# The loop of a long cross-attention: the split of each later pair's negative maximum on GpSimd, the output rows in three batches, and the value-output products behind the loop

## The edit

GpSimd takes over the four operations that split the negative maximum of pairs 1 to 7; VectorE keeps the reduction itself and all of pair 0. VectorE copies the row of the maximum after the third chunk of the next pair instead of the fourth. The output rows (a small product, a reciprocal and a masked multiplication) are made for pairs 0 to 3, 4 to 6 and 7 together, where they were made for every pair. The eight products of the value and output weights, made between the groups of the last pair before, come behind the loop in the place of eight matmuls on zeros, and ScalarE copies their results where VectorE did. The fillers between the first pair's chunks (value projections) come two chunks later. The query's bf16 parts are masked first and split then; one filler's subtraction on VectorE moves behind the variance of an earlier normalisation. Some semaphores are also renamed or shared.

```diff
+ROW_BATCHES = [(0, 4), (4, 7), (7, 8)]
...
@ GpSimd, behind the split of the keys
+            for hp in range(1, PAIRS):
+                b = hp % 2
+                gp.wait_ge(ready("nm_max"), hp)
+                if hp >= 2:
+                    gp.wait_ge(ready("nm_row_ps"), hp - 1)
+                gp.tensor_copy(nmp[:, b, 0:1], nm[:, b, 0:1]).then_inc(ready("nm_split"), 1)
+                gp.wait_ge(ready("nm_split"), 3 * hp - 2)
+                gp.tensor_tensor(out=nm[:, b, 1:2], in0=nm[:, b, 0:1], in1=nmp[:, b, 0:1], op=ALU.subtract).then_inc(ready("nm_split"), 1)
+                gp.wait_ge(ready("nm_split"), 3 * hp - 1)
+                gp.tensor_copy(nmp[:, b, 1:2], nm[:, b, 1:2]).then_inc(ready("nm_split"), 1)
+                gp.wait_ge(ready("nm_split"), 3 * hp)
+                gp.tensor_tensor(out=nmp[:, b, 2:3], in0=nm[:, b, 1:2], in1=nmp[:, b, 1:2], op=ALU.subtract)\
+                    .then_inc(ready("nm_parts"), 1)
...
@ TensorE
             def turn_max(hp):
                 pe.wait_ge(ready("nm_parts"), hp + 1)
                 if hp >= 2:
-                    pe.wait_ge(ready("o_rows"), hp - 1)
+                    pe.wait_ge(ready("o_acc"), hp - 1)
+                if hp == ROW_BATCHES[0][1] + 1:
+                    pe.wait_ge(ready("o_rows"), 1)
...
-            def output_rows(hp):
-                pe.wait_ge(ready("o_acc"), hp + 1)
-                pe.matmul(PS[:, 6 + hp % 2, 128:145], oacc[:, hp, :], co("sumsel"), start=True, stop=True).then_inc(ready("o_rows_ps"), 1)
+            def output_rows(n):
+                a, b = ROW_BATCHES[n]
+                pe.wait_ge(ready("o_acc"), b)
+                for i, hp in enumerate(range(a, b)):
+                    mm = pe.matmul(PS[:, 6 + (b - 1) % 2, 128 + 17 * i:145 + 17 * i], oacc[:, hp, :], co("sumsel"), start=True, stop=True)
+                mm.then_inc(ready("o_rows_ps"), 1)
...
             def value_output_weights(h):
                 if h == 0:
                     pe.wait_ge(ready("wattn_in"), 64)
-                    pe.wait_ge(ready("part_max"), NC * PAIRS)
-                pe.matmul(PS[:, h % 2, (h // 2) * 128:(h // 2) * 128 + 128], WAVT[:, h * 128:h * 128 + 128],
+                pe.matmul(PS[:, 2 + h % 2, (h // 2) * 128:(h // 2) * 128 + 128], WAVT[:, h * 128:h * 128 + 128],
                           WAO[:, h * 128:h * 128 + 128], start=True, stop=True).then_inc(ready("wvo_ps"), 1)
...
                 max_scores(0, n)
-                if n % 2 == 0 and n < 12:
-                    fill(f"m{n // 2}")
+                if n % 2 == 0 and n >= 2:
+                    fill(f"m{n // 2 - 1}")
...
-                    if g == ROWS_AT and hp >= 1:
-                        output_rows(hp - 1)
-                    if g == TURN_AT and hp + 1 < PAIRS:
-                        turn_max(hp + 1)
+                    if g == ROWS_AT:
+                        for n, (_, b) in enumerate(ROW_BATCHES):
+                            if b == hp:
+                                output_rows(n)
                     if g in VALUES_AT:
                         for k in range(*VALUES_AT[g]):
                             if NC * hp + k >= 0:
                                 probs_values(*divmod(NC * hp + k, NC))
-                    if hp == PAIRS - 1 and 1 <= g <= H1:
-                        value_output_weights(g - 1)
+                    if g == TURN_AT and hp + 1 < PAIRS:
+                        turn_max(hp + 1)
             for g in range(8, NC):
                 probs_values(PAIRS - 1, g)
-            pe.wait_ge(ready("wvo"), 2)
+            pe.wait_ge(ready("part_max"), NC * PAIRS)
             keep_clock(1, 3)
-            output_rows(PAIRS - 1)
+            output_rows(2)
...
-            keep_clock(8, 3)
+            for h in range(H1):
+                value_output_weights(h)
             transpose_xn(pe, 4)
-            keep_clock(1, 3)
+            keep_clock(1, 6)
...
@ ScalarE, behind the exponentials
+            for e in range(2):
+                ac.wait_ge(ready("wvo_ps"), H1 - 1 + e)
+                ac.activation(WVO[:, e * 512:e * 512 + 512], PS[:, 2 + e, :], ACT.Copy).then_inc(ready("wvo"), 1)
...
@ VectorE
+            normalise(ve, 1, between=lambda: fill("a1"))
...
-            ve.tensor_copy(q1p[:, 0, :], PS[:, 0, 0:T]).then_inc(chain, one())
-            settle()
-            ve.tensor_tensor(out=q1r[:, 0, :], in0=PS[:, 0, 0:T], in1=q1p[:, 0, :], op=ALU.subtract).then_inc(chain, one())
-            settle()
-            ve.tensor_copy(q1p[:, 1, :], q1r[:, 0, :]).then_inc(chain, one())
-            settle()
-            ve.tensor_tensor(out=q1p[:, 2, :], in0=q1r[:, 0, :], in1=q1p[:, 1, :], op=ALU.subtract).then_inc(chain, one())
-            settle()
-            for part in range(3):
-                ve.tensor_tensor(out=q1m[:, part, :].rearrange("p (a t) -> p a t", a=2), in0=bcast(q1p[:, part, :], 2),
-                                 in1=co("qmask").rearrange("p (a t) -> p a t", a=2), op=ALU.mult).then_inc(ready("q1_masked"), 1)
+            ve.tensor_tensor(out=q1f[:, 0, :].rearrange("p (a t) -> p a t", a=2), in0=bcast(PS[:, 0, 0:T], 2),
+                             in1=co("qmask").rearrange("p (a t) -> p a t", a=2), op=ALU.mult).then_inc(chain, one())
+            settle()
+            ve.tensor_copy(q1m[:, 0, :], q1f[:, 0, :]).then_inc(ready("q1_masked"), 1)
+            ve.wait_ge(ready("q1_masked"), 1)
+            ve.tensor_tensor(out=q1f[:, 1, :], in0=q1f[:, 0, :], in1=q1m[:, 0, :], op=ALU.subtract).then_inc(chain, one())
+            settle()
+            ve.tensor_copy(q1m[:, 1, :], q1f[:, 1, :]).then_inc(ready("q1_masked"), 1)
+            ve.wait_ge(ready("q1_masked"), 2)
+            ve.tensor_tensor(out=q1m[:, 2, :], in0=q1f[:, 1, :], in1=q1m[:, 1, :], op=ALU.subtract).then_inc(ready("q1_masked"), 1)
...
-            def output_rows(hp):
-                ve.wait_ge(ready("o_rows_ps"), hp + 1)
-                ve.reciprocal(col[:, 40:41], PS[:, 6 + hp % 2, 144:145]).then_inc(chain, one())
+            def output_rows(n):
+                a, b = ROW_BATCHES[n]
+                rows = PS[:, 6 + (b - 1) % 2, 128:128 + 17 * (b - a)].rearrange("p (n c) -> p n c", c=17)
+                o = on1[:, a * 16:b * 16].rearrange("p (n c) -> p n c", c=16)
+                ve.wait_ge(ready("o_rows_ps"), n + 1)
+                ve.reciprocal(col[:, 40:40 + b - a], rows[:, :, 16]).then_inc(chain, one())
                 settle()
-                ve.scalar_tensor_tensor(out=on1[:, hp * 16:hp * 16 + 16], in0=PS[:, 6 + hp % 2, 128:144], scalar=col[:, 40:41],
-                                        in1=co("h2mask"), op0=ALU.mult, op1=ALU.mult).then_inc(ready("o_rows"), 1)
+                if b - a == 1:
+                    ve.scalar_tensor_tensor(out=on1[:, a * 16:b * 16], in0=rows[:, 0, 0:16], scalar=col[:, 40:41],
+                                            in1=co("h2mask"), op0=ALU.mult, op1=ALU.mult).then_inc(ready("o_rows"), 1)
+                    return
+                ve.tensor_tensor(out=o, in0=rows[:, :, 0:16], in1=col[:, 40:40 + b - a].unsqueeze(2).to_broadcast([128, b - a, 16]),
+                                 op=ALU.mult).then_inc(chain, one())
+                settle()
+                ve.tensor_tensor(out=o, in0=o, in1=bcast(co("h2mask"), b - a), op=ALU.mult).then_inc(ready("o_rows"), 1)
             for hp in range(PAIRS):
                 b = hp % 2
...
                     k = NC * hp + n
                     ve.wait_ge(ready("max_scores"), k + 1)
                     ve.tensor_reduce(mx1[:, b, n:n + 1], PS[:, k % MAX_BANKS, 0:w], X, ALU.max).then_inc(ready("part_max"), 1)
-                    if n == 0 and hp >= 3:
-                        output_rows(hp - 3)
-                    if n == 3 and hp >= 2:
+                    if n == 0 and hp == ROW_BATCHES[0][1] + 2:
+                        output_rows(0)
+                    if n == 2 and hp >= 2:
                         max_row(hp - 1)
                     if n == 8 and hp >= 2:
                         keep_output(hp - 2)
                 ve.wait_ge(ready("part_max"), NC * (hp + 1))
+                if hp >= 1:
+                    if hp >= 2:
+                        ve.wait_ge(ready("nm_parts"), hp - 1)
+                    ve.tensor_reduce(nm[:, b, 0:1], mx1[:, b, :], X, ALU.max, negate=True).then_inc(ready("nm_max"), 1)
+                    continue
                 ve.tensor_reduce(nm[:, b, 0:1], mx1[:, b, :], X, ALU.max, negate=True).then_inc(chain, one())
                 settle()
                 ve.tensor_copy(nmp[:, b, 0:1], nm[:, b, 0:1]).then_inc(chain, one())
...
                 settle()
                 ve.tensor_tensor(out=nmp[:, b, 2:3], in0=nm[:, b, 1:2], in1=nmp[:, b, 1:2], op=ALU.subtract)\
                     .then_inc(ready("nm_parts"), 1)
-                if hp == 0:
-                    max_row(0)
-            output_rows(PAIRS - 3)
+                max_row(0)
             max_row(PAIRS - 1)
             keep_output(PAIRS - 2)
```

(40 more changed lines are left out.)

## What the kernel has to compute

```
q = (ln(x) @ Wq).reshape(64, 16, 8)                 # 64 tokens
k, v = split(ctx @ Wkv)                             # 6272 rows, 16 heads of 8
scores = q . k + rel_bias[buckets]                  # 16 x 64 x 6272
attn = softmax(scores)                              # over the 6272 keys
x = x + (attn @ v) @ Wo
x = x + self_attention(ln(x))                       # needs WAV * WAO of 8 heads
x = x + moe(ln(x))
```

## Where the time went without the edit

| what | value |
|---|---|
| time, median of 3 runs | 201.87 us (201.72 to 202.18) |
| profiled execution: its own time | 202.17 us |
| profiled execution: span | 200.3 us |
| TensorE busy | 186.8 us (93%) |
| VectorE busy | 136.0 us (68%) |
| ScalarE busy | 97.8 us (49%) |
| GpSimd busy | 26.2 us (13%) |
| granted TensorE clock, mean | 1.0 of full speed |

### Profiler output for the unedited kernel

How to read it: one execution, slowest core, us unless ns; L and a number is a source line. 1 busy time by engine, 2 the same in 40 slices (tenths; PEclk the granted TensorE clock), 3 DMA queues, 4 the chain that set the end, 5 groups by cost and what they waited for, 6 DMA issues and landing times.

```text
span 200.3 us, 5481 instructions
## 1 busy us (share of the span) xinstructions
PE 186.8 (93%) x2264; PEld 120.2 (60%) x2264; DVE 136.0 (68%) x378; ACT 97.8 (49%) x203; POOL 26.2 (13%) x38
## 2 busy tenths in 40 slices
PE   7998999989989899999999999999999998988993
PEld 2465864334648587466858676767677863344372
DVE  1588546867645559899898989898983134764931
ACT  3246205565544465267565656566668550200940
POOL 2170011747542100000000000000000001201000
PEclk9999999999999999999999999999999999999999
DMA  6999999175957667767986159950000000000000
GB/s 216 417 322 290 373 429 389 24 229 195 259 225 180 235 175 206 207 171 241 371 216 186 52 152 305 422 244 3 2 3 3 0 3 0 0 3 0 0 3 7
DMA packets 15288, 33.84 MB, mean 169 GB/s; under 512 B 2064, under 2 KB 8528, under 8 KB 14481
## 3 DMA queue, kind: packets, MB, share of 16 engines
q1 hardware_dynamic: 15120, 33.37, 51.5%
q10 hardware_dynamic: 144, 0.13, 0.3%
HBM read 28.64 MB, written 4.85 MB: 167 GB/s over the span
## 4 chain that ended last, share of the span: by engine, by line
PE 58%; DVE 26%; issue 7%; ACT 6%; POOL 1%; POOLq 0%; DVEq 0%; ACTq 0%
DVE mx L1306 11%; PE PS L728 9%; PE PS L712 8%; PE PS L685 6%; PE PS L462 5%; PE PS L457 4%; PE PS L422 4%; PE PS L516 3%; PE PS L864 2%; DVE cols L1090 2%; PE PS L504 1%; PE PS L744 1%; DVE bias_tiles L1050 1%; ACT ctxN L999 1%; PE PS L615 1%
## 5 line engine op out<-in xcount | busy, mean ns | idle before, releaser
L977 ACT ACTIVATE f<-PS 128x512 f32<-128x512 f32 (+1 forms) x104 | 52.9, 574 | 31.8 <-PE PS L712 30.9
L1306 DVE TENSOR_REDUCE mx<-PS 128x1 f32<-128x512 f32 (+1 forms) x104 | 62.9, 653 | 7.3 <-PE PS L685 6.2
L422 PE MATMUL PS<-zeros 128*128 128x512 bf16 x93 | 27.6, 411 | 1.1 <-POOL ones_row L349 1.1
L728 PE MATMUL PS<-f,v_ones 128*17 128x128 f32 x784 | 27.5, 274 | 0.1
L728 PEld LDWEIGHTS PS<-f,v_ones 128*17 128x17 f32 x784 | 20.2, 97 | 4.8 <-issue 3.2
L712 PE MATMUL PS<-q_stacked,k_parts 99*128 99x128 bf16 x196 | 19.6, 219 | 1.2 <-DVE q_stacked L1286 0.9
L712 PE MATMUL PS<-q_stacked,ctxN 99*128 99x128 bf16 x196 | 19.7, 219 | 0.9 <-DVE q_stacked L1286 0.6
L337 POOL TENSOR_TENSOR rstd<-vareps,first_sb 64x1 f32<-64x1 f32 x6 | 3.3, 546 | 121.0 <-DVE vareps L402 111.8
L685 PE MATMUL PS<-k_parts,q_stacked 96*128 96x512 bf16 (+1 forms) x52 | 18.8, 369 | 0.0
L685 PE MATMUL PS<-ctxN,q_stacked 96*128 96x512 bf16 (+1 forms) x52 | 18.0, 369 | 0.6 <-DVE mx L1306 0.2
L712 PEld LDWEIGHTS PS<-q_stacked,ctxN 99*128 99x128 bf16 x196 | 13.4, 97 | 7.4 <-issue 2.7
(11 more groups left out here) (287 smaller groups left out, 260.0 us busy)
## 6 DMA issues: line engine op xcount, KB each, us to landing
f<-f_dram SPq DMA_DIRECT2D x2, 2048.0 KB, 13.8
ctxT<-ctx_t_dram SPq DMA_DIRECT2D x5, 512.0 KB, 7.1
ctxN<-ctx_n_dram SPq DMA_DIRECT2D x5, 512.0 KB, 7.3
ctxT<-up_dram SPq DMA_DIRECT2D x2, 1024.0 KB, 7.8
scratch<-down_dram SPq DMA_DIRECT2D x2, 1024.0 KB, 9.3
k_rows<-k_parts SPq DMA_DIRECT2D x3, 640.0 KB, 6.2
k_parts<-k_rows SPq DMA_DIRECT2D x12, 144.0 KB
k_rows<-k_parts SPq DMA_DIRECT2D x3, 512.0 KB, 6.2
```

Source lines behind the costliest of these rows:

```text
L422: pe.matmul(PS[:, bank, :], zeros[:, :], zeros[:, :].unsqueeze(1).to_broadcast([128, 4, 128]), start=True, stop=True)
L728: mm = pe.matmul(PS[32 * i:32 * i + 17, 6 + hp % 2, 0:128], VX[:, 4 * g + i, hp, :], Pr[:, k % PROB_SLOTS, i * 128:i * 128 + 128], start=( ...
L977: ac.activation(Pr[:, k % PROB_SLOTS, 0:w], PS[:, MAX_BANKS + k % ST_BANKS, 0:w], ACT.Exp).then_inc(ready("probs"), 1)
L1306: ve.tensor_reduce(mx1[:, b, n:n + 1], PS[:, k % MAX_BANKS, 0:w], X, ALU.max).then_inc(ready("part_max"), 1)
```

## Expected

The prediction took the head-pair loop to be bound by TensorE and VectorE in turn, TensorE waiting at boundaries for the row of the maximum. 2.4 + 0.9 + 1.6 + 0.3 - 0.2 = 5.0 us gave 196.9 us, range 195.0 to 199.3.

## Timing with the edit

Faster: a run takes 1.6% less time than it did.

The changed kernel takes 198.63 us (median of 4 runs, 198.23 to 199.18) against 201.94 us before (4 runs): 3.31 us less, ratio 0.9837, 95% interval 0.9806 to 0.9869. Its profiled execution took 198.23 us, with a span of 196.4 us.

What follows compares the result with a forecast made beforehand.

Steps and rivals of the forecast that it cites:

- The split taken off VectorE lets TensorE set the pace: Pair boundaries: with the split, most output rows and one chunk off its line, VectorE has slack and TensorE sets the pace.
- GpSimd's four steps take about 1 us and don't end last: GpSimd's split of the maximum: about 1 us with hand-offs; the turning comes behind more TensorE work than that.
- The slower case: GpSimd's steps take about 1.15 us each, six boundaries grow by some 1.4 us each: 207.7 us; chance of slower 0.06.
- 0.4 us at each of six boundaries: 2.4 us: Boundaries between head pairs: TensorE's wait for the row of the maximum goes, 0.4 us at each of six, 2.4 us.
- 1.6 us in the last pair: Last pair: value-output products leave; ScalarE's waits shrink by 0.9 us for each full stretch, 1.6 us in all.
- 0.9 us at the loop's start: Loop's start: VectorE waited 0.96 us for chunks behind a filler; later fillers feed it earlier, 0.9 us.
- The query's split: Split of the query into bf16 parts: loses two steps, 0.3 us gained.
- The products behind the loop: Behind the loop: products replace clock-keeping matmuls, hidden by a wait for GpSimd's power but for about 0.2 us lost.
- The filler said to move in an earlier normalisation: Earlier normalisation: the moved filler counts as nothing, TensorE being busy there.

## Review

### Why the prediction was right, and which sizes were off

The forecast was 196.9 us, 5.0 us faster, in a range of 195.0 to 199.3; it came out 198.63 us, 3.31 us faster. The direction and the place were right, but a third of the expected gain did not come, and the part that gave the change its name hardly took part. The main causes of the 3.3 us, as the runs show them, are two. TensorE no longer waits for the row of the maximum at the pair boundaries: a plain pair, from the bias product of one middle pair to that of the next, went from 10.21 to 9.72 us, and the loop from the first to the last pair's bias product became 1.93 us shorter. And the value-output products left the last pair: with them put back, all else as changed, the time rose from 198.63 to 200.28 us.

**"The split taken off VectorE lets TensorE set the pace."** The pace came but for 0.11 us a pair; the reason did not hold. With the split put back on VectorE, all else as changed, the kernel took 198.69 us and plain pairs 9.71 us. The forecast summed what left VectorE's line (split, output rows, one chunk) and didn't ask which part was needed. Before, TensorE waited 0.48 us for the row at each plain boundary: two matmuls started 0.70 us apart there that start 0.22 us apart without a wait. The split on GpSimd as the only edit left 0.23 us of it (200.90 us), and so did the whole change with the row still copied after the fourth chunk (199.34 us, plain pair 9.84), because VectorE then has to reduce a chunk that TensorE makes right ahead of the turning. Copying the row one chunk earlier is the part that nothing replaced: in every kernel that does so the wait for the row is gone from the plain boundaries. It has a price, which the forecast had not: VectorE reduces the fourth chunk later, and TensorE waits for a free bank of the maxima, 0.32 us a pair where the earlier copy is the only edit (201.08 us) and 0.11 us in the changed kernel. Beside the earlier copy either the batching of the output rows or the split makes the line short enough: plain pairs take 9.71 us with batches and no split, 9.84 with the split and no batches, where the 0.13 us are TensorE's own products, not a wait.

VectorE did not slip the copy past a reduction queued ahead of it. The Trainium skill says of its queue that it is strictly first in, first out, and of matmuls that they complete in program order ("PSUM — Partial Sum Buffer", Engine vs sequencer instructions). The trace agrees: with the split alone the turning ran from 121.92 to 122.14 us and the copy started at 122.74, behind the reduction of a chunk.

**"GpSimd's four steps take about 1 us and don't end last."** Right: 0.97 us from 118.34 to 119.31, and 1.44 us to spare before the turning. The slower case, steps of 1.15 us, did not occur: they take 0.19 us each.

**"0.4 us at each of six boundaries: 2.4 us."** Off by its count. The price of one was close: 10.21 us before against 9.84 with the output rows still made once per pair is 0.37 us, the 0.48 us for the row less the 0.11 for the bank. But only five boundaries paid it. The first gave 0.24 us, and the last took 0.11 us more: there ScalarE, not the row, ends TensorE's wait of 0.25 us, before and after. Together that is 1.96 us. Batching the output rows added nothing to it, since their products on TensorE only move: a plain pair gains 0.12 to 0.13 us, and the pair that makes four at once pays 0.8 us (10.52 beside 9.71). The loop is equally long with rows per pair, 69.59 us, and in batches, 69.62.

**"1.6 us in the last pair."** The total was close: with the products put back the stretch from the last pair's bias product to the turning of the output grew by 1.46 us. Its shares were not: the forecast gave the products 0.9 us of ScalarE's wait of 1.23 us, but without them, and with one pair's output rows in the same place as before, 0.54 us stayed, so they were worth 0.69 there. And the sum lacked that the output rows of three pairs now stand in this pair, where one pair's stood: made per pair they leave the stretch at 10.40 us, in batches at 10.84. So 1.0 us net.

**"0.9 us at the loop's start."** The forecast read VectorE's waits for chunks behind a filler there. VectorE did end that much earlier: from the query's selection to the first pair's maximum it took 11.20 us before and 10.36 after. But TensorE's program order kept most of it. The split was done at 79.97 us, and the turning came at 80.57, behind these (timeline of the changed kernel, TensorE):

```profile
79.08 0.27 PE L777 MATMUL PS<-zeros 128*128 128x128 bf16 x2 [0.24 <-ACT v_ones L938]
79.20 0.38 PE L699 MATMUL PS<-ctxN,q_stacked 96*128 96x512 bf16 x1
...
80.05 0.60 PE L436 MATMUL PS<-zeros 128*128 128x512 bf16 x2
80.57 0.22 PE L714 MATMUL PS<-bconst_sb,nm_parts 128*3 128x128 bf16 x1
```

The last filler now comes behind the last chunks, so TensorE waits for ScalarE's copy of it, and then makes three chunks of the second pair and two matmuls on zeros before it turns the row. Of 0.84 us, 0.29 reached the path. The waits for VectorE that the forecast read were real; what stood behind them on the other engine was not read.

**The small terms.** The query's split gave 0.23 us for 0.3. The products behind the loop cost nothing for 0.2: from the turning of the output to the next projection 4.10 us before and 4.11 after, since they fit into the wait for the normalisation. The filler said to move in an earlier normalisation holds no VectorE operation at all (its slot in the code, a1, only has half a unit), so no subtraction moved there, and the forecast's nothing was right.

The sum by these sizes is 1.93 + 0.29 + 1.01 + 0.23 + 0.03 = 3.49 us in the profiled executions, against 3.31 us in the medians.

### What to carry to other kernels

When several edits shorten one engine's line ahead of a wait, they don't add: price the wait, find the first edit that is long enough, and test each alone and each undone. A consumer that copies a result for another engine should not stand, in its own program order, behind work that the other engine issues late; moving the copy by one place took away the last 0.23 us of the wait, which the offload had left, but the work that it overtakes comes later, and whoever waits for that must be counted too. Count such waits from start to start of pipelined matmuls: here the idle time shown was 0.32 us and the delay 0.48. Batching small matmuls for a slack engine's sake moves their cost on the bounding engine, and one must look where it lands, above all in a last stage that nothing overlaps.

### What the runs showed of the hardware

Operations on 128x1 were little dearer on GpSimd than on VectorE: 186 to 193 ns against 156 to 164 ns, and from start to start in the dependent chain about 0.26 us against 0.19 us. The rows of the changed kernel's groups that write or read the maximum (min/median/max in ns):

```profile
L379 POOL CAST nm_parts<-nm x7: 186/186/187, 89.2 to 148.3; 128x1 bf16<-128x1 f32 x7
L385 POOL TENSOR_TENSOR nm_parts<-nm,nm_parts x7: 192/193/193, 90.0 to 149.1; 128x1 bf16<-128x1 f32 x7
...
L1351 DVE CAST nm_parts<-nm x1: 156/156/156, 79.2 to 79.2; 128x1 bf16<-128x1 f32 x1
```

GpSimd ran them while VectorE reduced from PSUM, and the reductions were not slowed: three chunks took 1.89 us beside GpSimd's steps (from 118.41 us) and 1.88 us in the kernel with the split back on VectorE (from 118.83 us). The seven repetitions of each step differ by at most 2 ns; no run shows them without VectorE's reductions. The Trainium skill says that GpSimd shares its SBUF interfaces with VectorE, with contention for VectorE instructions in a 2-port mode or with two SBUF inputs ("GPSIMD Engine Reference", 1. Specifications). The reductions here read one input, from PSUM, so these rows don't test it.
